# Attention on Trainium2: softmax row sums by ScalarE's accumulator instead of by a matmul with ones

## The diff under test

The row sums no longer come from a matmul with ones. After VectorE has taken the maxima of a query-major score tile, ScalarE applies Exp to the same PSUM tile in place with the negated maximum as bias, and its accumulator gives the row sums of those 128 queries. The scale 1/sqrt(32) moves out of the Exp into the head-norm weights, once. There are three score banks instead of two, the third from the bank of the sums, and a bank is free again when ScalarE has summed it. The sums are kept in two sets, by the parity of the unit. In step 6 VectorE takes the reciprocals of 128 x 16 sums and copies them 32 times side by side; in step 11 TensorE transposes them into a bank that the projections use, and in step 12 ScalarE copies them to SBUF; in the last step VectorE multiplies the whole 128 x 512 output bank at once. The copy of the maxima into the stack, one ScalarE instruction of 4 x 2048 before, becomes two ScalarE copies of 4 x 512 (heads 0 and 1) and one VectorE copy for heads 2 and 3, and the first key-major scores wait for their own head's copy.

```diff
-NORM_AFTER, ATTN_HIGH_AT, ATTN_LOW_AFTER = (15, 15, 0, 1), 2, 3
+INVERT_AFTER, INVERSE_AT, INVERSE_SAVE_AT, ATTN_HIGH_AT, ATTN_LOW_AFTER = 6, 11, 12, 0, 0
+NB = 3
...
-        bank_max = [ps("max0"), ps("max1")]
+        bank_max = [ps("max0"), ps("max1"), ps("max2")]
         bank_exp = [ps("exp0"), ps("exp1")]
-        bank_o, bank_sum = ps("o"), ps("sum")
+        bank_o = ps("o")
...
+            for a in (head_w, head_b):
+                last = nc.gpsimd.tensor_scalar(a[:, :], a[:, :], float(1.0 / np.sqrt(np.float32(HD))), None, ALU.mult)
...
-            def normalise(W, c):
-
-                at = slice(c * P, (c + 1) * P)
-                if c == 0:
-                    dve.wait_ge(pv_done, T * W + T)
-                nc.vector.reciprocal(inverse[:, at], bank_sum[:, at]).then_inc(dve_step, 1)
+            def spread_max(U, par):
+
+                dve.wait_ge(maxrow_saved, 2 * U + 1)
+                nc.vector.tensor_copy(stack[ROW:ROW + HG, par, 2:HG, :],
+                                      stack[ROW:ROW + HG, par, 0, :].bitcast(F32).unsqueeze(1).broadcast_to((HG, 2, S))
+                                      ).then_inc(maxrow_spread, 1)
+
+            def invert(U, par):
+
+                dve.wait_ge(summed, T * HG * (U + 1))
+                if counts(U):
+                    dve.wait_ge(inverse_done, U)
+                nc.vector.reciprocal(sums[:, par], sums[:, par]).then_inc(dve_step, 1)
                 dve.wait_ge(dve_step, steps.next())
-                last = nc.vector.tensor_tensor(bank_o[:, at], bank_o[:, at], inverse[:, at], ALU.mult)
...
+                nc.vector.tensor_copy(inverses[:, :, :].rearrange("p t (h i) -> p t h i", h=HG),
+                                      sums[:, par].unsqueeze(3).broadcast_to((P, T, HG, HD))).then_inc(inverted, 1)
+
+            def normalise(W):
+
+                dve.wait_ge(pv_done, T * W + T)
+                dve.wait_ge(inverse_saved, W + 1)
+                nc.vector.tensor_tensor(bank_o[:, :], bank_o[:, :], inverse[:, :], ALU.mult).then_inc(attn_done, 1)
...
+                    if i == INVERT_AFTER:
+                        invert(U, g % 2)
+                    if i == SAVE_MAX_AT and left >= 1:
+                        spread_max(U + 1, (g + 1) % 2)
+                    if i == T * HG - 1:
+                        normalise(U)
...
+            def sum_exps(U, par, i):
+
+                h, t = divmod(i, T)
+                act.wait_ge(max_done, T * HG * U + i + 1)
+                if i == 0 and counts(U - 1):
+                    act.wait_ge(inverted, U - 1)
+                nc.scalar.activation(bank_max[i % NB][:, :], bank_max[i % NB][:, :], ACT.Exp,
+                                     bias=neg_max[:, t, ROW + h:ROW + h + 1],
+                                     accum_out=sums[:, par, t, h:h + 1]).then_inc(summed, 1)
+
+            def save_inverse(U):
+                act.wait_ge(inverse_done, U + 1)
+                if counts(U):
+                    act.wait_ge(attn_done, U)
+                nc.scalar.activation(inverse[:, :], bank_t[0][:, :], ACT.Copy).then_inc(inverse_saved, 1)
+
             def save_max(U, par):
                 act.wait_ge(maxrow_done, U + 1)
-                nc.scalar.activation(stack[ROW:ROW + HG, par, 0:HG, :],
-                                     bank_max[1][ROW:ROW + HG, :].unsqueeze(1).broadcast_to((HG, HG, S)),
-                                     ACT.Copy).then_inc(maxrow_saved, 1)
+                for h in range(2):
+                    nc.scalar.activation(stack[ROW:ROW + HG, par, h, :], bank_max[1][ROW:ROW + HG, :],
+                                         ACT.Copy).then_inc(maxrow_saved, 1)
...
                 for i in range(T * HG):
+                    if left >= 1 and i >= 1:
+                        for m in within(QS_DONE, i - 1):
+                            sum_exps(U + 1, (g + 1) % 2, m)
                     for m in within(KS_DONE, i):
                         exps(U, m)
...
+                if i == 0 and counts(U):
+                    pe.wait_ge(summed, T * HG * U)
                 if i == 1 and counts(U):
-                    pe.wait_ge(maxrow_saved, U)
-                if i >= 2:
-                    pe.wait_ge(max_done, T * HG * U + i - 1)
-                mm(bank_max[i % 2][:, :], stack[0:ROW, par, h, t * P:(t + 1) * P], stack[0:ROW, par, HG + h, :],
+                    pe.wait_ge(maxrow_saved, 2 * U)
+                if i >= NB:
+                    pe.wait_ge(summed, T * HG * U + i - NB + 1)
+                mm(bank_max[i % NB][:, :], stack[0:ROW, par, h, t * P:(t + 1) * P], stack[0:ROW, par, HG + h, :],
                    start=True, stop=True).then_inc(score_done, 1)
...
             def transpose_max(U):
                 pe.wait_ge(max_done, T * HG * (U + 1))
+                pe.wait_ge(summed, T * HG * U + T * HG - 2)
...
-                if i == 0:
-                    pe.wait_ge(maxrow_saved, U + 1)
+                if i < 2:
+                    pe.wait_ge(maxrow_saved, 2 * U + i + 1)
+                elif i == 2:
+                    pe.wait_ge(maxrow_spread, U + 1)
...
-                for bank, sums in ((bank_o, False), (bank_sum, True)):
-                    for h in range(HG):
-                        at = slice(h * HD, (h + 1) * HD)
-                        last = mm(bank[at, :], ones[:, :] if sums else v[:, g, kt, at], probs[:, kt % 2, h, :],
-                                  start=kt == 0, stop=kt == T - 1, tile_position=(0, h * HD))
+                for h in range(HG):
+                    at = slice(h * HD, (h + 1) * HD)
+                    last = mm(bank_o[at, :], v[:, g, kt, at], probs[:, kt % 2, h, :],
+                              start=kt == 0, stop=kt == T - 1, tile_position=(0, h * HD))
                 last.then_inc(pv_done, 1)
+
+            def spread_inverse(U):
+
+                pe.wait_ge(inverted, U + 1)
+                for t in range(T):
+                    last = nc.tensor.transpose(bank_t[0][:, t * P:(t + 1) * P], inverses[:, t, :], ident[:, :])
+                last.then_inc(inverse_done, 1)
...
+                    if i == INVERSE_AT:
+                        if left >= 2:
+                            pe.wait_ge(nTlo_done, 2 * (U + 2) + 1)
+                        elif counts(U):
+                            pe.wait_ge(inverse_saved, U)
+                        spread_inverse(U)
```

More of the change, by code:

```diff
@@ L27 @@
 EPS = 1e-5
-DVE_STEPS, POOL_STEPS = 55, 40
+DVE_STEPS, POOL_STEPS = 31, 40
 KS_DONE = tuple(min(4 * (i + 1) // 3, T * HG) for i in range(16))
@@ L120, in attention_phase @@
         ident = sb("ident", [P, P])
-        ones = sb("ones", [P, HD])
         minus_half = sb("minus_half", [P, T * HG])
@@ L145, in attention_phase @@
         probs = sb("probs", [P, 2, HG, S])
+        sums = sb("sums", [P, 2, T, HG])
+        inverses = sb("inverses", [P, T, GQ])
         inverse = sb("inverse", [P, S])
+        scratch = sb("scratch", [P, D])
         attnT_hi = sb("attnT_hi", [P, G, S], F32R)
@@ L175, in attention_phase @@
         stacked = [sem("stacked%d" % h) for h in range(HG)]
-        score_done, max_done = sem("score_done"), sem("max_done")
-        maxrow_done, maxrow_saved = sem("maxrow_done"), sem("maxrow_saved")
+        score_done, max_done, summed = sem("score_done"), sem("max_done"), sem("summed")
+        inverted, inverse_done, inverse_saved = sem("inverted"), sem("inverse_done"), sem("inverse_saved")
+        maxrow_done, maxrow_saved, maxrow_spread = sem("maxrow_done"), sem("maxrow_saved"), sem("maxrow_spread")
         keyscore_done, exp_done, pv_done = sem("keyscore_done"), sem("exp_done"), sem("pv_done")
@@ L266, in _ @@
                                     base=0, pattern=[[-1, P]], channel_multiplier=1).then_inc(const_done, 1)
-            nc.gpsimd.memset(ones[:, :], 1.0).then_inc(const_done, 1)
             nc.gpsimd.memset(neg_max[:, :, :], 0.0).then_inc(const_done, 1)
@@ L349, in _ @@
             pool.wait_ge(pool_step, steps.next())
+            for a in (head_w, head_b):
+                last = nc.gpsimd.tensor_scalar(a[:, :], a[:, :], float(1.0 / np.sqrt(np.float32(HD))), None, ALU.mult)
+            last.then_inc(pool_step, 1)
+            pool.wait_ge(pool_step, steps.next())
             for s in range(2):
@@ L365, in _ @@
             steps = Steps()
-            dve.wait_ge(const_done, 3)
+            dve.wait_ge(const_done, 2)
             for half in range(2):
@@ L380, in x_stats @@
                 nc.vector.bn_stats(stats[:, t, :], z[:, t, :])
-                nc.vector.scalar_tensor_tensor(inverse[:, :], z[:, t, :], 1.0, rh_w[:, :], ALU.mult, ALU.mult,
+                nc.vector.scalar_tensor_tensor(scratch[:, :], z[:, t, :], 1.0, rh_w[:, :], ALU.mult, ALU.mult,
                                                accum_out=per_step[:, t:t + 1]).then_inc(dve_step, 1)
@@ L463, in row_max @@
                         dve.wait_ge(maxrow_done, U)
```

(51 more changed lines are left out.)

## The computation

```python
q = rotary((ln(x) @ q_w + q_b).reshape(b, c, 16, 32).transpose(0, 2, 1, 3), x)
k, v = heads(ln(x) @ kv_w + kv_b); k = rotary(k, x)
qn, kn = ln(q, ln_w, ln_b), ln(k, ln_w, ln_b)
scores = einsum('bhqd,bhkd->bhqk', qn, kn) / sqrt(32)
attn = softmax(scores, axis=-1)
a = einsum('bhqk,bhkd->bhqd', attn, v)
return a.transpose(0, 2, 1, 3).reshape(b, c, dims) @ out_w + out_b
```

## The kernel as it stood

| | |
|---|---|
| time, median of 3 runs | 2236.64 us (2232.69 to 2237.25) |
| profiled execution, its own time | 2232.11 us |
| profiled execution, span | 2230.2 us |
| TensorE busy | 1920.9 us (86%) |
| VectorE busy | 1545.1 us (69%) |
| ScalarE busy | 935.2 us (42%) |
| GpSimd busy | 860.9 us (39%) |
| mean granted TensorE clock | 0.929 |

### Its profile

The page is one execution under the profiler, slowest core; times in us unless marked ns, Lnnn a source line. Parts: engine busy times, 40 slices in busy tenths (PEclk is TensorE's granted clock), DMA queues, the critical chain, the costliest instruction groups (busy, mean ns, idle before and its releaser), DMA issues. The chain is left out here.

```text
span 2230.2 us, 29863 instructions
## 1 busy us (share of the span) xinstructions
PE 1920.9 (86%) x9560; PEld 1373.8 (62%) x9560; DVE 1545.1 (69%) x3014; ACT 935.2 (42%) x1564; POOL 860.9 (39%) x785
## 2 busy tenths in 40 slices
PE   5589999999999999999884999999976988988873
PEld 4455665656556555555532788888865766776652
DVE  4557778686786867767654666666645788888776
ACT  2044444444444444444342222222213677667653
POOL 1567758577575766857510222222220000000000
PEclk9789999999999999999987999999997999999976
DMA  4123132321322213222214111111112112122111
GB/s 139 29 52 86 45 109 47 94 58 39 106 54 87 56 52 89 56 72 52 75 48 155 38 57 56 61 58 69 57 45 92 52 44 76 61 72 76 57 38 57
DMA packets 90749, 148.73 MB, mean 67 GB/s; under 512 B 16560, under 2 KB 19632, under 8 KB 90672
## 3 DMA queue, kind: packets, MB, share of 16 engines
q1 hardware_dynamic: 90672, 147.76, 22.0%
HBM read 63.82 MB, written 33.55 MB: 44 GB/s over the span
## 5 line engine op out<-in xcount | busy, mean ns | idle before, releaser
L626 ACT ACTIVATE a_probs<-a_exp 128x512 f32<-128x512 f32 x512 | 290.6, 594 | 474.4 <-PE a_exp L735 470.5
L464 DVE TENSOR_REDUCE a_neg_max<-a_max 128x1 f32<-128x512 f32 x512 | 338.2, 687 | 211.0 <-PE a_max L720 207.3
L720 PE MATMUL a_max<-a_stack 96*128 96x512 f32 x512 | 233.6, 474 | 40.0 <-DVE a_neg_max L464 33.5
L311 POOL TENSOR_TENSOR a_rstd<-a_rstd,a_minus_half 128x16 f32<-128x16 f32 x64 | 191.8, 2997 | 71.4 <-DVE a_rstd L449 71.4
L735 PE MATMUL a_exp<-a_stack 100*128 100x512 f32 x512 | 196.5, 426 | 24.5 <-ACT a_probs L626 18.6
L697 PE MATMUL a_t<-a_w_hi,a_zT_hi 128*128 128x384 f32 x512 | 188.8, 369 | 32.1 <-DVE a_v L430 24.1
L720 PEld LDWEIGHTS a_max<-a_stack 96*128 96x128 f32 x512 | 99.6, 196 | 159.7 <-DVE a_neg_max L464 97.9
L698 PE MATMUL a_t<-a_w_lo,a_zT_hi 128*128 128x384 f32 x512 | 183.5, 358 | 0.0
L699 PE MATMUL a_t<-a_w_hi,a_zT_lo 128*128 128x384 f32 x512 | 183.1, 358 | 0.0
L1027 POOL TENSOR_TENSOR r_part<-r_part 128x512 f32<-128x512 f32 x32 | 45.8, 1431 | 314.9 <-DVE r_part L1074 314.9
L1777 PE MATMUL f_l<-f_h_hi,f_w_hi 128*128 128x512 f32 x240 | 105.0, 438 | 56.3 <-DVE f_h_lo L1476 55.1
(11 more groups left out here) (243 smaller groups left out, 4823.5 us busy)
## 6 DMA issues: line engine op xcount, KB each, us to landing
a_stack<-a_nT_hi SPq DMA_DIRECT2D x512, 64.0 KB, 2.0
a_stack<-a_nT_lo SPq DMA_DIRECT2D x256, 64.0 KB, 2.0
a_z<-x SPq DMA_DIRECT2D x8, 1024.0 KB, 6.7
a_y<-x SPq DMA_DIRECT2D x8, 1024.0 KB, 5.3
x<-a_y SPq DMA_DIRECT2D x8, 1024.0 KB, 4.2
r_xn<-x SPq DMA_DIRECT2D x8, 1024.0 KB, 5.6
r_cn<-ctx SPq DMA_DIRECT2D x8, 1024.0 KB, 7.7
x<-r_xn SPq DMA_DIRECT2D x8, 1024.0 KB, 4.3
```

The lines of the kernel that those rows point to most:

```text
L311: nc.gpsimd.tensor_tensor(rstd[:, c], rstd[:, c], minus_half[:, :], ALU.pow).then_inc(pool_step, 1)
L464: nc.vector.tensor_reduce(neg_max[:, t, ROW + h:ROW + h + 1], bank_max[i % 2][:, :], AX_X, ALU.max, negate=True).then_inc(max_done, 1)
L626: nc.scalar.activation(probs[:, kt % 2, h, :], bank_exp[i % 2][:, :], ACT.Exp, scale=float(1.0 / np.sqrt(np.float32(HD)))).then_inc(exp_do ...
L720: mm(bank_max[i % 2][:, :], stack[0:ROW, par, h, t * P:(t + 1) * P], stack[0:ROW, par, HG + h, :], start=True, stop=True).then_inc(score_d ...
```

## Expected

TensorE was taken to set the pace, busy 126.7 of 136 us a batch. From 2236.6 us, 90 us of TensorE work came off and 21 us of gaps and end losses went on: 2168 us, range 2130 to 2215.

## Timing with the edit

Faster: a run takes 2.3% less time than it did.

| | before | after |
|---|---|---|
| time, median | 2235.92 us (2232.69 to 2237.25) | 2185.07 us (2181.36 to 2188.33) |
| span of the profiled execution | 2230.2 us | 2179.4 us |
| TensorE busy | 1920.9 us | 1812.4 us |
| VectorE busy | 1545.1 us | 1477.7 us |
| ScalarE busy | 935.2 us | 1253.1 us |

The changed kernel is faster: ratio 0.9774, 95% interval 0.9755 to 0.9794, which is 51 us. The forecast was 2168 us, range 2130 to 2215.

What follows compares the result with a forecast made beforehand.

Steps and rivals of the forecast that it cites:

- TensorE sets the pace, so a net 90 us of its work leaves the time, but for 21 us: TensorE per group: matmuls with ones save 3.4 us, transposes add 0.63; net 2.8 us, 90 us over 32 groups.
- VectorE falls to about 23 us a unit, and the sum gives that no value: VectorE loses four reciprocals of 0.95 us and four multiplications of 0.30, gains about 2.5 us; no term in the sum.
- 0.5 us of new gaps a unit, 16 us: Scores wait for matmul, maximum and exponential through three banks, and in-order ScalarE serves two streams: 0.5 us a group.
- The new exponential costs 0.59 us and 0.1 us for its accumulator: ScalarE gains 16 such exponentials a group, going from 14.8 to about 26 us, under TensorE's new 28.9.
- The first scores and the last batch lose 5 us: At the attention's ends, less TensorE work covers ScalarE; 5 us added to the time.
- The way to slower, half of the new exponentials exposed as waits of TensorE: 4.8 us a group exposed while TensorE waits for ScalarE: group grows 2.0 us, kernel about 2300 us; slower 0.08.

## Looking back

### Why the forecast time was near, and which steps of it were wrong

The kernel took its softmax row sums from ScalarE's accumulator instead of from matmuls with ones, and went from 2235.9 to 2185.1 us. The main cause of the 51 us is a balance of three parts: less work for TensorE, less for VectorE, and more for ScalarE. Each has a kernel of its own:

- **TensorE's matmuls with ones.** With them alone taken away the kernel before went from 2234.3 to 2173.8 us, 60.5 us faster, of 100.0 us of TensorE busy time.
- **VectorE's reciprocals and small multiplications.** With these alone replaced by one multiplication the kernel before went to 2168.4 us, 66 us faster, for 124 us of VectorE busy time. The change takes only 67 us off VectorE (1545.1 to 1477.7), so its own share of the 66 us was not measured.
- **ScalarE's exponentials with their accumulator.** With the exponential shrunk to one column the changed kernel took 2133.7 us in one run, and with it whole 2185.1 us: they cost 51 us. Without the accumulator alone it took 2159.5 us, so 25.5 us of the cost is the accumulator's.

With the exponential at one column all of the rest of the change is in place: both reliefs, the transposes and copies that it adds, the third score bank and the moved items. That kernel is 2234.3 - 2133.7 = 101 us faster, less than 60.5 + 66 = 126.5 us; the ScalarE work took half of the 101 us back. No run takes the third bank, the split copy of the maxima or the moved items alone, so what they are worth within the 101 us stays open.

Point by point:

- *TensorE sets the pace, so a net 90 us of its work leaves the time, but for 21 us.* Wrong as a conversion. TensorE was busy 126.6 of 136.0 us a batch, but with the matmuls with ones taken away alone its busy time fell by 100.0 us and the kernel's time by only 60.5. The rest became waits, for VectorE's maxima and ScalarE's exponentials: TensorE was busy 93% of the time before and 88% without the ones. The amount removed was put a little low: in the changed kernel TensorE's busy time fell by 13.9 us a batch, where the forecast had 2.8 x 4 = 11.2.
- *VectorE falls to about 23 us a unit, and the sum gives that no value.* This is the step that failed outright. Its busy time was forecast well (429.5 of 600 us at a period of 32.7 us is 23.4 us), but the relief of VectorE alone (124 us of its busy time, almost twice what the change takes off) is worth 66 us, and the forecast gave no reason for putting it at nothing beyond TensorE's setting the pace. The four reciprocals stood at the seam of two units in VectorE's list, ahead of the head means. GpSimd centres the head norms with these means, ScalarE squares the result, and ScalarE's next exponentials stand behind that square; TensorE waits for them. Without the reciprocals ScalarE's wait for GpSimd (21.0 us in 600) and TensorE's for those exponentials (11.0 us) are gone, while the scores' wait for the row maxima stays as it was (14.6 and 14.9 us). The larger part, 41.8 of 68.1 us of span, is TensorE's busy time: the same matmuls at a higher clock. At one seam before, TensorE was busy 2.83 of 4 us, and the next 4 us ran at a granted clock of 0.62 of 2.4 GHz, an average of stretches at 1.2 and at 2.4 GHz; over 600 us the clock rose from 0.97 to 1.00 without the reciprocals. The changed kernel, with its longer waits for ScalarE, stays at 0.96, so this part does not show there.
- *0.5 us of new gaps a unit, 16 us.* Too small. Gaps rose from 9.4 to 18.0 us a batch, 2.1 us a unit, about 69 us over 32 units (57.7 us over the whole of the two profiled executions). The wait of the query-major scores for the release of their bank grew from 14.6 us (for VectorE's maxima) to 48.5 us (for ScalarE's sums) in 600 us. The mechanism, ScalarE serving two streams in order, was named; its size was missed.
- *The new exponential costs 0.59 us and 0.1 us for its accumulator.* Its record is 686 ns and the read of the accumulator 232 ns. They overlap: back to back the starts stand 0.66 us apart (575.98 and 576.64 us), against 0.57 us for the same exponential in place without the accumulator. So the accumulator's 0.1 us was sized well as ScalarE's time. ScalarE's total was close too (about 26 us a unit forecast, 457.9 of 600 us or 24.9 us measured). What missed is what this time does to TensorE: each exponential holds a score bank, and with the accumulator alone left out the changed kernel took 2159.5 us, 25.5 us less.
- *The first scores and the last batch lose 5 us.* Half right. The first scores lose 5.1 us, and the last batch gains 14.4 us.
- *The way to slower, half of the new exponentials exposed as waits of TensorE.* 16 exponentials a unit at 0.66 us are 338 us over 32 units; 51 us, 15% of that, was exposed, so it stayed far from the 50% that the way to slower needed.

So the time landed only 17 us above the forecast because errors nearly cancelled, and that was luck: the value missing for VectorE stood against the too high conversion of TensorE's work and the too small ScalarE cost.

The effect of VectorE's list depends on place. Taking four pairs of a reciprocal and a multiplication a unit away from the seam of two units before the change saved 66 us, for 124 us of VectorE busy time. Put into steps 6, 8, 11 and 13 of that relieved kernel, four such pairs cost 142 us, for 157 us. Put at the seam of the changed kernel they cost 190 us, for 149 us. At the seam of the kernel before, TensorE has a long run of projection matmuls (4.7 us of them at one such seam, 594.6 to 599.3 us) and needs no maximum for it; in mid-unit every step brings scores whose bank VectorE must free, and TensorE's wait for the maxima rose from 14.9 to 54.4 us in 600 us. In the changed kernel the pairs raise ScalarE's wait for GpSimd's head norms from 14.6 to 78.5 us in 600, the key-major scores' wait for ScalarE from 13.1 to 30.9 and the projections' wait for VectorE's saves from 6.3 to 35.3, and the clock falls from 0.96 to 0.87; how much each of these is worth stays open.

The Trainium skill, on the page "Perfetto Trace Analysis", section "Identifying the Most-Contended Engine", says to take the engine with the highest occupancy and to "Optimize this engine first". It warns there that the busy time of matmuls is a poor measure of how close TensorE is to its roofline, and names the busy share of weight loads as one to use instead. By plain busy time TensorE, at 93%, would have been the only target; by its weight loads, 356.41 of 600 us or 59%, it stands below VectorE, at 74%. Here the relief of VectorE was worth as much as that of TensorE, and the warning agrees with these traces: TensorE was "busy" all of the 4 us at clock 0.62 while it started 14 matmuls. The section "Matmul Optimizations" of the same page of the Trainium skill says that the matmul engine scales its power with utilization, and that matmuls should therefore run back to back in batches. The traces agree in part: before, the clock fell behind the stretch in which TensorE was busy 2.83 of 4 us, but in the changed kernel a stretch with 2.33 of 4 us was followed by one at 1.00.

### What to carry to other kernels

When several engines pass a tile around through few banks, don't price work as hidden because its engine is 70% busy: look at what stands in its list behind that work, and follow it through the other engines' lists to the instruction for which TensorE waits. Price each engine's part of a change alone, and expect only a share of the busy time removed from the busiest engine to arrive (here 60.5 of 100.0 us). Work moved into a loop that holds a bank, the accumulator's share included, is not priced at nothing until a run shows that it is hidden (here the new exponentials cost 51 us although ScalarE was busy only 76% of the stretch).

### What the runs showed of the hardware that was not expected

- An Exp over a 128x512 PSUM tile in place takes 686 ns with an accumulator and 685 ns without (the run without the accumulator shows the row below), so its record doesn't shorten; but the read of the accumulator, a separate record of 232 ns, is gone, the next start comes 0.57 instead of 0.66 us later, and 25.5 us of the kernel are gone with it. Exp from PSUM to SBUF on the same shape has a record of 603 ns; it also reads no bias from SBUF, and no run shows which of the two makes the difference.

```profile
L638 ACT ACTIVATE a_max<-a_max,a_neg_max 128x512 f32<-128x512 f32 x308 | 200.2, 685 | 8.7 <-DVE a_neg_max L473 8.4
```

- A reciprocal of 128x128 fp32 takes 0.94 to 0.95 us on VectorE, from PSUM as from SBUF; that is more than a maximum over 512 columns (0.687 us); a reciprocal of 128x16 takes 0.24 us.
- A short dry stretch of TensorE can be paid twice: before, 4 us with 1.17 us of gaps were followed by 4 us at clock 0.62, and with the reciprocals gone the clock between 400 and 1000 us rose from 0.97 to 1.00. It is not paid each time: in the changed kernel 4 us with 1.67 us of gaps were followed by 4 us at clock 1.00.

```profile
588.00:592.00 4.00, 2.33 (x12) 1.53 (x11) 3.65 (x8) 3.87 (x9) 2.53 (x2) 1.00 0.44 107
592.00:596.00 4.00, 4.00 (x24) 2.67 (x23) 3.61 (x8) 3.42 (x9) 3.81 (x3) 1.00 0.40 98
```
